# A conditioned adapter and nine-expert MoE on eight cores: a seeded y bank, down products four halves behind, two more halves split

## The chip, the cores and the metric

One Trainium2 chip, eight NeuronCores. Every core runs the same program on its own 8 of the 64 batch rows (256 tokens), with no exchange between cores. The metric is device time in microseconds of the slowest core; lower is better.

## What is computed

Per batch row a language id picks an adapter; its layer-normed output is added to x. Then eight experts and a shared one, each a gated feed-forward layer, are weighted and added. Cut to what matters (B=64, S=32, D=128, A=32, L=10, E=8, F=512):

```python
h = relu(x @ W1[lang] + b1[lang])
y = x + h @ W2[lang] + b2[lang]
normed = (y - mean(y)) * rsqrt(var(y) + 1e-5)
x = x + normed * gamma[lang] + beta[lang]
outs = [silu(x @ Wg[e]) * (x @ Wu[e]) @ Wd[e] for e in range(8)]
shared = silu(x @ Sg) * (x @ Su) @ Sd
x = x + (1 - sg) * sum_e(p[e] * outs[e]) + sg * shared
```

## The kernel before

The program is written per engine, in the order in which each engine runs it, with semaphores between them; there is no scheduler. So an instruction whose wait is not over holds everything behind it on its engine.

**Front.** SyncE (SP) loads `small_in` (x with the features on the partitions, W1, and small tables), then `w2_in`, then the expert weights, nine times 512 KB (`gu_raw`, gate and up) and nine times 256 KB (`dn_raw`, down). While they travel TensorE (PE) runs 16 dummy matmuls (`busy(WARM)`). All ten languages' adapters are computed as one matrix of 320 rows in three blocks (`hidden`); `push_away` adds a huge negative number to the rows of the other languages, so that the Relu clears them. ScalarE (ACT) does the Relu of blocks 0 and 2 (L271), VectorE (DVE) that of block 1 (L351). `y` lies token-major in two PSUM banks, one per group t of 128 tokens: `token_major(t)` (L479) puts x there by a matmul with the identity, and `adapted(t)` (L490) adds three blocks of `hid @ w2`. DVE then takes the statistics (`normalise`, L361 and L363) and subtracts the mean and multiplies by gamma (`centre`, L368); GpSimd (POOL) takes the power -1/2 (`rstd`, L243); DVE makes a diagonal of it (`diagonal`, L373); and PE turns the whole back to feature-major in `plus_norm(t)` (L504), on top of beta and x (`plus_beta`). Three dummy matmuls (`busy(FILL)`) stand between `plus_norm(0)` and `plus_norm(1)`. ACT copies the result out as `x2T` (L306).

**Experts.** Nine experts are cut in two halves each of 256 hidden features, 18 halves g in all, and a half is 512 columns (two blocks of 256 tokens). Per half PE computes gate and up, ACT takes `silu` of gate (L277), DVE multiplies it by up (`product`, L394) into `h`, and PE adds `down` of it to one bank that collects all halves, `down_ps`. The up product reads `xs`, the input already scaled by the expert's weight. In the chain of waits a plain fp32 matmul of 256 columns is two pieces of 0.22 us, an fp32r one is one piece of 0.12 us. From expert 1 on, gate and up are three fp32r products of operands split into a high and a low part (`three`, L522 to L524). The high part is a copy by ACT (`gu_hi` L283, `xs_hi` L287, `dn_hi` L292, `h_hi` L299), the low part a subtraction on DVE (`gu_lo` L390, `dn_lo` L407, `h_lo` L413), and for `xs_lo` on POOL (L258, for expert 1 on DVE, L386). `down` is split in the same way for the halves listed in `SPLIT`; the others run plain fp32 (L576).

**What sets the order.** In step g PE runs gate(g), up(g) and down(g - LAG), with LAG = 3. gate(g) waits for product(g - 3), since there are three banks for gate and for up; product(g) waits for down(g - 5), since there are five buffers for h; a split down waits for its `h_lo` and `dn_lo`. ACT and DVE make `h_hi` and `h_lo` of half g - 1 in their step g. The scaled inputs `xs` are made by DVE for expert 0 and by POOL for the others, those of experts 1 and 2 as soon as `x2T` is there (L247), the later ones as the halves go by (L254).

Of the kernel before, what the change touches and what calls it, by code (L numbers as in the profile page):

```python
# [18 lines left out]

def adapter_moe(nc, small, w2, tables, gate_up, down, outT):  # L20

# [24 lines left out]

    NP, NH, NW = 3, 5, 5
    LAG = 3
    WARM, FILL = 16, 3

    SPLIT = [4, 5, 6, 7, 8, 9, 10, 11, 12, 13, 14, 15, 16]
    SPLIT_DOWN = sorted({g // HALVES for g in SPLIT})
    NS = 3

    ctx = ExitStack()
    with ctx:
# [6 lines left out]
        def sem(name):  # L63
            return ctx.enter_context(nc.semaphore(name))
# [7 lines left out]
        small_in = sb("small_in", [P, small.shape[1]])  # L72
        x_in, w1_in, gates_in, b1_in, lang_bits, shared_in = (small_in[:, a:z] for a, z in zip(at, at[1:]))
        w2_in = sb("w2_in", [P, KA, D])
        tables_in = sb("tables_in", [P, 2, D])
# [48 lines left out]
        s_small = sem("s_small")  # L124
        s_w2 = sem("s_w2")
        s_tables = sem("s_tables")
        s_gu = [sem(f"s_gu{e}") for e in range(EX)]
# [99 lines left out]
        def _(pool):  # L227
# [17 lines left out]
            pool.wait_ge(s_x2T, TT)  # L245
            for e in (1, 2):
                nc.gpsimd.tensor_tensor(by_batch(xs[:, e, :]), by_batch(x2T[:, :]), each_token(coef[:, e, :]),  # L247
                                        ALU.mult).then_inc(s_xs_pool, 1)
            for g in range(G - 4):
# [3 lines left out]
                if half == 0 and e + 3 < EX:  # L253
                    nc.gpsimd.tensor_tensor(by_batch(xs[:, e + 3, :]), by_batch(x2T[:, :]), each_token(coef[:, e + 3, :]),  # L254
                                            ALU.mult).then_inc(s_xs_pool, 1)
                elif half == 1:
                    pool.wait_ge(s_xshi, e + 2)
                    nc.gpsimd.tensor_tensor(xs_lo[:, e + 2, :], xs[:, e + 2, :], xs_hi[:, e + 2, :].bitcast(F32),  # L258
                                            ALU.subtract).then_inc(s_xslo_pool, 1)

        @block.scalar
        def _(act):
# [22 lines left out]
            def input_high(e):  # L285
                act.wait_ge(s_xs_pool, e)
                nc.scalar.activation(xs_hi[:, e, :], xs[:, e, :], ACT.Copy).then_inc(s_xshi, 1)  # L287
# [21 lines left out]
            weight_high(1, 0)  # L309
            weight_high(1, 1)  # L310
            silu_of(0)
            input_high(1)
            silu_of(1)
            input_high(2)
            weight_high(2, 0)
            weight_high(2, 1)
            for g in range(2, G):
# [6 lines left out]
                if half == 1 and e + 1 in SPLIT_DOWN:  # L324
                    down_high(e + 1)
                if half == 0 and e + 2 < EX:
                    input_high(e + 2)
                if e + 2 < EX:
                    weight_high(e + 2, half)

        @block.vector
        def _(dve):
# [95 lines left out]
            for g in range(2, G - 1):  # L428
                product_of(g)
                if split_half(g - 1) is not None:  # L430
                    h_low(g - 1)
                e, half = divmod(g, HALVES)
                if half == 0 and e in SPLIT_DOWN:
                    down_low(e)
                if e + 2 < EX:
                    weight_low(e + 2, half)
            h_low(G - 2)
            dve.wait_ge(s_down, G - NH)
# [9 lines left out]
        def _(pe):  # L448
# [5 lines left out]

            busy(WARM)

            pe.wait_ge(s_small, 16)
# [15 lines left out]
            push_away(2)  # L473
            pe.wait_ge(s_ident, 1)
            def tok(t):
                return slice(t * P, (t + 1) * P)

            def token_major(t):
                nc.tensor.matmul(y_ps[t][:, 0:D], x_in[:, tok(t)], ident[:, :], start=True, stop=False)  # L479

            def adapted(t):

                for i in range(KA):
# [7 lines left out]
                mm.then_inc(s_y, 1)  # L491

# [20 lines left out]
            adapted(1)  # L513
            gamma_of(1)
            plus_beta(0)
            plus_beta(1)
            plus_norm(0)
            busy(FILL)
            plus_norm(1)
# [96 lines left out]

INPUTS = ["small", "w2", "tables", "gate_up", "down"]

# [39 lines left out]
```

## Time and profile before

| what | value |
|---|---|
| median of 3 runs | 56.71 us (56.61 to 56.78) |
| the profiled execution's own time | 56.29 us |
| its span on the slowest core (core 0) | 54.5 us; the others 53.5 to 54.4 us |
| granted TensorE clock, mean of every core | 1.000 |
| PE / PEld busy | 92% / 86% of the span |
| DVE / ACT / POOL busy | 75% / 65% / 28% |
| DMA | 7.84 MB, all weights there by slice 21 of 40 |

The span runs from the first to the last instruction of a core; the 1.8 us between it and the execution's own time lie around it. "Busy" of PE is from the start of a matmul to its modelled end, and neighbouring matmuls overlap, so a step's cost is read from the distance between starts. The chain of work that ended last is followed back from the last instruction; pieces of it are cut at the end of the piece before, so on PE it runs some 0.2 us behind the starts in the timeline.

### The profile page before, as it was taken

To read this page: it belongs to the slowest core of one execution; us is meant where nothing else is said; L and a number is where in the kernel's file an instruction comes from. 1 tells how busy PE (TensorE), PEld (TensorE's weight loads), DVE (VectorE), ACT (ScalarE), POOL (GpSimd) and SP (SyncE) were. 2 spreads that over 40 slices of the span, in tenths; PEclk is the share of its full clock that TensorE was granted. 3 is DMA by queue.
4 is the path that set the end of the run, shared out by engine and by line. 5 is a ranking of instruction groups with operands and counts; after the bars stand their busy time and mean duration, and the time that the engine had idled before them with its cause. 6 is when DMAs were issued, how large, how long until landed. Compare 5 with 4: busy or idle time off the path is not lost.

```text
span 54.5 us, 1350 instructions; the slowest of 8 cores (53.5 to 54.5 us)
## 1 busy us (share of the span) xinstructions
PE 50.2 (92%) x374; PEld 46.7 (86%) x374; DVE 40.9 (75%) x79; ACT 35.2 (65%) x71; POOL 15.1 (28%) x28
## 2 busy tenths in 40 slices
PE   1996999999999999999999999999999999999900
PEld 1663789779889999999999999999999999999700
DVE  0202664828999999998999999999999988578030
ACT  0064062239999958499799899999989564680000
POOL 3820001608595635052240414424015000000000
DMA  0299999999989999999810000000000000000002
GB/s 0 33 250 270 229 289 302 329 286 313 305 292 365 322 355 274 305 387 341 319 54 14 0 0 6 0 0 0 0 0 0 12 0 0 0 0 6 0 0 96
DMA packets 3051, 7.84 MB, mean 144 GB/s; under 512 B 346, under 2 KB 612, under 8 KB 3044
## 3 DMA queue, kind: packets, MB, share of 16 engines
q1 hardware_dynamic: 3024, 7.74, 45.4%
q8 instruction: 3, 0.05, 0.5%
q14 instruction: 4, 0.03, 0.3%
q10 hardware_dynamic: 20, 0.01, 0.1%
HBM read 7.62 MB, written 0.13 MB: 142 GB/s over the span
## 4 chain that ended last, share of the span: by engine, by line
PE 86%; DMA 7%; issue 1%; DVE 1%; DVEq 0%
PE down_ps L576 8%; DMA small_in<-in_small 7%; PE up_ps L522 7%; PE gate_ps L522 7%; PE gate_ps L523 7%; PE gate_ps L524 7%; PE up_ps L524 7%; PE up_ps L523 7%; PE down_ps L524 6%; PE down_ps L522 6%; PE down_ps L523 6%; PE gate_ps L531 3%; PE up_ps L550 3%; PE gate_ps L460 3%; PE up_ps L490 2%; PE gate_ps L490 1%
## 5 line engine op out<-in xcount | busy, mean ns | idle before, releaser
L277 ACT ACTIVATE silu<-gate_ps 128x512 f32<-128x512 f32 x18 | 10.7, 596 | 4.3 <-PE gate_ps L524 4.1
L394 DVE TENSOR_TENSOR h<-up_ps,silu 128x512 f32<-128x512 f32 (+1 forms) x18 | 12.0, 669 | 1.3 <-ACT silu L277 1.2
L390 DVE TENSOR_TENSOR gu_lo<-gu_raw,gu_hi 128x512 fp32r<-128x512 f32 x16 | 11.7, 739 | 0.2
L522 PE MATMUL gate_ps<-x2T_hi,gu_hi 128*128 128x256 f32 x32 | 9.9, 311 | 0.0
L283 ACT ACTIVATE gu_hi<-gu_raw 128x512 fp32r<-128x512 f32 x16 | 9.8, 622 | 0.0
L413 DVE TENSOR_TENSOR h_lo<-h,h_hi 128x512 fp32r<-128x512 f32 x13 | 9.1, 699 | 0.3 <-issue 0.3
L523 PE MATMUL gate_ps<-x2T_hi,gu_lo 128*128 128x256 f32 x32 | 9.0, 280 | 0.0
L524 PE MATMUL gate_ps<-x2T_lo,gu_hi 128*128 128x256 f32 x32 | 8.9, 278 | 0.0
L522 PE MATMUL up_ps<-xs_hi,gu_hi 128*128 128x256 f32 x31 | 8.8, 283 | 0.0
L258 POOL TENSOR_TENSOR xs_lo<-xs,xs_hi 128x256 fp32r<-128x256 f32 x7 | 5.8, 835 | 10.5 <-ACT silu L277 10.5
L524 PE MATMUL up_ps<-xs_lo,gu_hi 128*128 128x256 f32 x31 | 8.7, 281 | 0.0
L523 PE MATMUL up_ps<-xs_hi,gu_lo 128*128 128x256 f32 x31 | 8.6, 279 | 0.0
L299 ACT ACTIVATE h_hi<-h 128x512 fp32r<-128x512 f32 x13 | 8.1, 624 | 0.5 <-DVE h L394 0.5
L524 PE MATMUL down_ps<-h_lo,dn_hi 128*128 128x256 f32 x26 | 7.4, 283 | 0.0
L523 PE MATMUL down_ps<-h_hi,dn_lo 128*128 128x256 f32 x26 | 7.3, 282 | 0.0
L522 PE MATMUL down_ps<-h_hi,dn_hi 128*128 128x256 f32 x26 | 7.3, 282 | 0.0
L254 POOL TENSOR_TENSOR xs<-x2T,coef 128x256 f32<-128x256 f32 x6 | 4.6, 770 | 6.6 <-ACT silu L277 5.2
L523 PEld LDWEIGHTS gate_ps<-x2T_hi,gu_lo 128*128 128x128 f32 x32 | 6.1, 190 | 0.1
L522 PEld LDWEIGHTS gate_ps<-x2T_hi,gu_hi 128*128 128x128 f32 x32 | 6.1, 189 | 0.1
L524 PEld LDWEIGHTS gate_ps<-x2T_lo,gu_hi 128*128 128x128 f32 x32 | 6.0, 189 | 0.0
L522 PEld LDWEIGHTS up_ps<-xs_hi,gu_hi 128*128 128x128 f32 x31 | 5.8, 188 | 0.1
L524 PEld LDWEIGHTS up_ps<-xs_lo,gu_hi 128*128 128x128 f32 x31 | 5.8, 188 | 0.0
(95 smaller groups left out, 87.7 us busy)
## 6 DMA issues: line engine op xcount, KB each, us to landing
gu_raw<-in_gate_up SPq DMA_DIRECT2D x9, 512.0 KB, 11.0
dn_raw<-in_down SPq DMA_DIRECT2D x9, 256.0 KB, 14.4
small_in<-in_small SPq DMA_DIRECT2D x1, 329.5 KB, 3.9
w_in<-in_w SPq DMA_DIRECT2D x1, 192.0 KB, 4.0
outT<-result SPq DMA_DIRECT2D x1, 128.0 KB, 1.7
tables_in<-in_tables ACTq DMA_DIRECT2D x1, 10.0 KB
```

What stands on the lines that cost most here:

```text
L254: nc.gpsimd.tensor_tensor(by_batch(xs[:, e + 3, :]), by_batch(x2T[:, :]), each_token(coef[:, e + 3, :]), ALU.mult).then_inc(s_xs_pool, 1)
L258: nc.gpsimd.tensor_tensor(xs_lo[:, e + 2, :], xs[:, e + 2, :], xs_hi[:, e + 2, :].bitcast(F32), ALU.subtract).then_inc(s_xslo_pool, 1)
L277: nc.scalar.activation(silu[:, g % NP, :], gate_ps[g % NP][:, :], ACT.Silu).then_inc(s_silu, 1)
L283: nc.scalar.activation(gu_hi[:, e % NW, m, :], gu_raw[:, e, m, :], ACT.Copy).then_inc(s_whi, 1)
L299: nc.scalar.activation(h_hi[:, n % NS, :], h[:, g % NH, :], ACT.Copy).then_inc(s_hhi, 1)
L390: nc.vector.tensor_tensor(gu_lo[:, e % NW, m, :], gu_raw[:, e, m, :], gu_hi[:, e % NW, m, :].bitcast(F32), ALU.subtract).then_inc(s_wlo, 1)
L394: nc.vector.tensor_tensor(h[:, g % NH, cols], up_bank(g, k)[:, cols], silu[:, g % NP, cols], ALU.mult).then_inc(s_h, 1)
L413: nc.vector.tensor_tensor(h_lo[:, n % NS, :], h[:, g % NH, :], h_hi[:, n % NS, :].bitcast(F32), ALU.subtract).then_inc(s_hlo, 1)
L522: nc.tensor.matmul(ps, a_hi, b_hi, start=first, stop=False)
L523: nc.tensor.matmul(ps, a_lo, b_hi, start=False, stop=False)
L524: return nc.tensor.matmul(ps, a_hi, b_lo, start=False, stop=last)
L576: mm = nc.tensor.matmul(down_ps[:, 0:N], dn_raw[:, e, d], h[:, g % NH, k * N:(k + 1) * N], start=g == 0 and k == 0, stop=g == G - 1 and k ...
```

## The change

Eight edits in one:

- A second, token-major copy of x (`xtok`, 128 KB) is loaded as the third transfer of SP's queue. ACT copies it into the two `y` banks (L283 of the new file) after two dummy matmuls of 128 columns have opened those banks; the two identity matmuls go.
- `adapted` runs blocks 0 and 1 for both token groups, then block 2 for both, and gamma follows.
- DVE takes the statistics of both token groups before it centres the first.
- The three dummy matmuls between the two `plus_norm` go.
- `xs` of expert 1 moves from POOL to DVE; POOL's first `xs` waits for half 0, and its later work is dealt to the halves anew. On ACT `xs_hi` of expert 1 goes ahead of the first `silu`.
- `LAG` is 4; `NH` (buffers of h) 6; `NS` (buffers of split h) 4.
- `h_hi` and `h_lo` are made two halves behind (`LATER`), on DVE after `gu_lo` instead of ahead of it.
- Halves 2 and 3 (expert 1) join `SPLIT`: `dn_hi`, `dn_lo`, `h_hi` and `h_lo` for them, and fp32r downs.

```diff
-    NP, NH, NW = 3, 5, 5
-    LAG = 3
-    WARM, FILL = 16, 3
-    SPLIT = [4, 5, 6, 7, 8, 9, 10, 11, 12, 13, 14, 15, 16]
+    NP, NH, NW = 3, 6, 5
+    LAG, LATER = 4, 2
+    WARM = 16
+    SPLIT = [2, 3, 4, 5, 6, 7, 8, 9, 10, 11, 12, 13, 14, 15, 16]
...
-    NS = 3
+    NS = 4
...
             sp.dma_start(w2_in[:, :, :], w2).then_inc(s_w2, 16)
+            sp.dma_start(xtok_in[:, :, :], xtok).then_inc(s_xtok, 16)
...
             act.wait_ge(s_small, 16)
+            act.wait_ge(s_xtok, 16)
+            for t in range(TT):
+                act.wait_ge(s_warm, t + 1)
+                nc.scalar.activation(y_ps[t][:, 0:D], xtok_in[:, t, :], ACT.Copy).then_inc(s_base, 1)
...
-                if split_half(g - 1) is not None and g < G - 1:
-                    h_high(g - 1)
+                if split_half(g - LATER) is not None and g < G - 1:
+                    h_high(g - LATER)
...
             normalise(0)
+            normalise(1)
             centre(0)
-            normalise(1)
...
-            nc.vector.tensor_tensor(by_batch(xs[:, 0, :]), by_batch(x2T[:, :]), each_token(coef[:, 0, :]), ALU.mult).then_inc(s_xs, 1)
+            for e in (0, 1):
+                nc.vector.tensor_tensor(by_batch(xs[:, e, :]), by_batch(x2T[:, :]), each_token(coef[:, e, :]),
+                                        ALU.mult).then_inc(s_xs, 1)
...
                 product_of(g)
-                if split_half(g - 1) is not None:
-                    h_low(g - 1)
                 e, half = divmod(g, HALVES)
-                if half == 0 and e in SPLIT_DOWN:
-                    down_low(e)
                 if e + 2 < EX:
                     weight_low(e + 2, half)
+                if split_half(g - LATER) is not None:
+                    h_low(g - LATER)
+                if half == (0 if e == EX - 1 else 1) and e in SPLIT_DOWN:
+                    down_low(e)
...
             busy(WARM)
+            for t in range(TT):
+                nc.tensor.matmul(y_ps[t][:, 0:D], filler[:, 0:P], filler[:, 0:D], start=True, stop=False).then_inc(s_warm, 1)
...
-            token_major(0)
-            token_major(1)
+            pe.wait_ge(s_base, TT)
             pe.wait_ge(s_w2, 16)
-            adapted(0)
+            adapted(0, (0, 1))
+            adapted(1, (0, 1))
+            adapted(0, (2,))
+            adapted(1, (2,))
...
-            busy(FILL)
```

On PE, between `push_away` of the last block and `gamma_of(1)`, the rows read before (up_ps and gate_ps are the two y banks, and in the L494 rows gamma's):

```order
L479 MATMUL up_ps<-ident,small_in 128x128 [waits s_ident]
L479 MATMUL gate_ps<-ident,small_in 128x128
L490 MATMUL up_ps<-w_in,hid 128x128 [waits s_w2,s_hid]
L490 MATMUL up_ps<-w_in,hid 128x128 [waits s_hid_mid]
L490 MATMUL up_ps<-w_in,hid 128x128 [waits s_hid,s_hid_b2]
L494 MATMUL up_ps<-tables_in,onehot 128x128 [waits s_tables,s_onehot]
L490 MATMUL gate_ps<-w_in,hid 128x128 [waits s_hid]
L490 MATMUL gate_ps<-w_in,hid 128x128 [waits s_hid_mid]
L490 MATMUL gate_ps<-w_in,hid 128x128 [waits s_hid,s_hid_b2]
```

and now:

```order
L510 MATMUL up_ps<-w_in,hid 128x128 [waits s_base,s_w2,s_hid]
L510 MATMUL up_ps<-w_in,hid 128x128 [waits s_hid_mid]
L510 MATMUL gate_ps<-w_in,hid 128x128 [waits s_hid]
L510 MATMUL gate_ps<-w_in,hid 128x128 [waits s_hid_mid]
L510 MATMUL up_ps<-w_in,hid 128x128 [waits s_hid,s_hid_b2]
L510 MATMUL gate_ps<-w_in,hid 128x128 [waits s_hid,s_hid_b2]
L515 MATMUL up_ps<-tables_in,onehot 128x128 [waits s_tables,s_onehot]
```

The identity matmuls are gone; the first bank now completes after five matmuls of `adapted` instead of three, the second straight after it.

On DVE, the statistics, the centring and the diagonals of both token groups, before:

```order
L361 BN_STATS stats<-up_ps 128x6 [waits s_third,s_y]
L363 BN_AGGR moments<-stats 128x2 [waits s_stats]
L368 SCALAR_TENSOR_TENSOR centered<-up_ps,moments,gamma_tok 128x128 [waits s_moments,s_gamma]
L361 BN_STATS stats<-gate_ps 128x6 [waits s_y]
L363 BN_AGGR moments<-stats 128x2 [waits s_stats]
L373 TENSOR_SCALAR diag<-ident,rstd 128x128 [waits s_ident,s_rstd]
```

and now:

```order
L380 BN_STATS stats<-up_ps 128x6 [waits s_third,s_y]
L382 BN_AGGR moments<-stats 128x2 [waits s_stats]
L380 BN_STATS stats<-gate_ps 128x6 [waits s_y]
L382 BN_AGGR moments<-stats 128x2 [waits s_stats]
L387 SCALAR_TENSOR_TENSOR centered<-up_ps,moments,gamma_tok 128x128 [waits s_moments,s_gamma]
L392 TENSOR_SCALAR diag<-ident,rstd 128x128 [waits s_ident,s_rstd]
```

The first centring has moved behind the second group's statistics.

On DVE, steps 4 and 5 of the loop over halves, before:

```order
L394 TENSOR_TENSOR h<-up_ps,silu 128x512 [waits s_silu,s_up]
L407 TENSOR_TENSOR dn_lo<-dn_raw,dn_hi 128x512 [waits s_dhi]
L390 TENSOR_TENSOR gu_lo<-gu_raw,gu_hi 128x512 [waits s_whi]
L394 TENSOR_TENSOR h<-up_ps,silu 128x512 [waits s_down,s_silu,s_up]
L413 TENSOR_TENSOR h_lo<-h,h_hi 128x512 [waits s_hhi]
L390 TENSOR_TENSOR gu_lo<-gu_raw,gu_hi 128x512 [waits s_whi]
```

and now:

```order
L413 TENSOR_TENSOR h<-up_ps,silu 128x512 [waits s_silu,s_up]
L409 TENSOR_TENSOR gu_lo<-gu_raw,gu_hi 128x512 [waits s_whi]
L432 TENSOR_TENSOR h_lo<-h,h_hi 128x512 [waits s_hhi]
L413 TENSOR_TENSOR h<-up_ps,silu 128x512 [waits s_silu,s_up]
L409 TENSOR_TENSOR gu_lo<-gu_raw,gu_hi 128x512 [waits s_whi]
L432 TENSOR_TENSOR h_lo<-h,h_hi 128x512 [waits s_hhi]
L426 TENSOR_TENSOR dn_lo<-dn_raw,dn_hi 128x512 [waits s_dhi]
```

`h_lo` (now of half g - 2) has moved behind `gu_lo`, and there is one of it in step 4 too, which had none.

## Rows read from the trace of the kernel before

**Rows 1.** The page: chain that ended last, shares of the span by engine.

```profile
PE 86%; DMA 7%; issue 1%; DVE 1%; DVEq 0%
```

**Rows 2.** Timeline of core 0, front: start us, us, engine, line, operation, [idle before].

```profile
1.48 0.42 SPq L206 DMA_DIRECT2D w_in<-in_w  x1
...
5.08 1.40 PE L460 MATMUL gate_ps<-small_in 128*128 128x256 f32 x4 [0.42 <-DMA small_in<-in_small]
...
6.69 0.47 ACT L271 ACTIVATE hid<-gate_ps,small_in 128x256 f32<-128x256 f32 x1 [1.97 <-PE gate_ps L464]
...
7.34 0.47 ACT L271 ACTIVATE hid<-up_ps,small_in 64x256 f32<-64x256 f32 x1 [0.18 <-PE up_ps L464]
...
7.52 0.99 PE L490 MATMUL up_ps<-w_in,hid 128*128 128x128 f32 x6
...
8.62 0.30 DVE L361 BATCH_NORM_STATS2 stats<-up_ps 128x6 f32<-128x128 f32 x1 [0.88 <-PE up_ps L490]
...
9.03 0.20 DVE L363 BATCH_NORM_AGGREGATE moments<-stats 128x2 f32<-128x9 f32 x1
```

**Rows 3.** The same timeline, second token group's statistics to the first gates.

```profile
10.06 0.20 DVE L363 BATCH_NORM_AGGREGATE moments<-stats 128x2 f32<-128x9 f32 x1
...
10.24 0.29 DVE L373 TENSOR_SCALAR diag<-ident,rstd 128x128 f32<-128x128 f32 x1
10.40 0.55 POOL L243 TENSOR_TENSOR rstd<-moments,neg_half 128x1 f32<-128x1 f32 x1 [0.48 <-DVE moments L363]
10.44 0.34 DVE L368 SCALAR_TENSOR_TENSOR centered<-gate_ps,moments,gamma_tok 128x128 f32<-128x128 f32 x1
...
11.07 0.29 DVE L373 TENSOR_SCALAR diag<-ident,rstd 128x128 f32<-128x128 f32 x1 [0.28 <-POOL rstd L243]
11.22 0.28 ACT L306 ACTIVATE x2T<-down_ps 128x128 f32<-128x128 f32 x1 [1.21 <-PE down_ps L504]
...
11.50 0.46 PE L504 MATMUL spare_ps<-diag,centered 128*128 128x128 f32 x2
...
11.79 1.96 PE L531 MATMUL gate_ps<-x2T,gu_raw 128*128 128x128 f32 x16
```

**Rows 4.** Chain that ended last, in order of time: start us, us, what.

```profile
7.69 0.83 PE up_ps L490 x6
...
8.75 0.67 PE gate_ps L490 x6
...
16.19 0.31 PE up_ps L522
```

**Rows 5.** DMA issues: out<-in, queue, KB each, us from issue to landing.

```profile
w_in<-in_w SPq DMA_DIRECT2D x1, 192.0 KB, 4.0
```

**Rows 6.** Chain in order of time: first gate matmul of steps 6 to 8; down(4).

```profile
23.92 0.12 PE gate_ps L522
...
26.20 0.12 PE gate_ps L522
...
27.61 0.12 PE down_ps L522
...
28.33 0.12 PE gate_ps L522
```

**Rows 7.** Timeline of POOL and DVE, where expert 1 begins.

```profile
12.47 1.62 POOL L247 TENSOR_TENSOR xs<-x2T,coef 128x256 f32<-128x256 f32 x2 [1.52 <-ACT x2T L306]
...
12.94 0.67 DVE L420 TENSOR_TENSOR x2T_lo<-x2T,x2T_hi 128x256 fp32r<-128x256 f32 x1
...
15.16 0.84 DVE L386 TENSOR_TENSOR xs_lo<-xs,xs_hi 128x256 fp32r<-128x256 f32 x1
```

**Rows 8.** Timeline of DVE: product of half 2; neighbours in steps 11, 12.

```profile
18.74 0.68 DVE L394 TENSOR_TENSOR h<-up_ps,silu 128x512 f32<-128x512 f32 x1
...
36.12 0.68 DVE L390 TENSOR_TENSOR gu_lo<-gu_raw,gu_hi 128x512 fp32r<-128x512 f32 x1
36.72 0.68 DVE L394 TENSOR_TENSOR h<-up_ps,silu 128x512 f32<-128x512 f32 x1
```

More of the change, by code:

```diff
@@ L17, with adapter_moe @@
 CORES = 8
-def adapter_moe(nc, small, w2, tables, gate_up, down, outT):
+def adapter_moe(nc, small, xtok, w2, tables, gate_up, down, outT):
     D, N = outT.shape
@@ L73, in adapter_moe @@
         x_in, w1_in, gates_in, b1_in, lang_bits, shared_in = (small_in[:, a:z] for a, z in zip(at, at[1:]))
+        xtok_in = sb("xtok_in", [P, TT, D])
         w2_in = sb("w2_in", [P, KA, D])
@@ L125, in adapter_moe @@
         s_w2 = sem("s_w2")
+        s_xtok = sem("s_xtok")
+        s_warm = sem("s_warm")
+        s_base = sem("s_base")
         s_tables = sem("s_tables")
@@ L245, in _, with scale_input, input_low @@
             pool.wait_ge(s_x2T, TT)
-            for e in (1, 2):
+            def scale_input(e):
                 nc.gpsimd.tensor_tensor(by_batch(xs[:, e, :]), by_batch(x2T[:, :]), each_token(coef[:, e, :]),
                                         ALU.mult).then_inc(s_xs_pool, 1)
-            for g in range(G - 4):
+            def input_low(e):
+                pool.wait_ge(s_xshi, e)
+                nc.gpsimd.tensor_tensor(xs_lo[:, e, :], xs[:, e, :], xs_hi[:, e, :].bitcast(F32),
+                                        ALU.subtract).then_inc(s_xslo_pool, 1)
+            for g in range(G - 3):
                 e, half = divmod(g, HALVES)
@@ L252, in _ @@
                 pool.wait_ge(s_up, g + 1)
[L253 to L259, printed above, removed]
+                if g == 0:
+                    scale_input(2)
+                elif half == 1 and e + 3 < EX:
+                    scale_input(e + 3)
+                elif half == 0:
+                    input_low(e + 1)
         @block.scalar
@@ L285, in input_high @@
             def input_high(e):
-                act.wait_ge(s_xs_pool, e)
+                if e == 1:
+                    act.wait_ge(s_xs, 2)
+                else:
+                    act.wait_ge(s_xs_pool, e - 1)
                 nc.scalar.activation(xs_hi[:, e, :], xs[:, e, :], ACT.Copy).then_inc(s_xshi, 1)
@@ L310, in _ @@
             weight_high(1, 1)
+            input_high(1)
             silu_of(0)
-            input_high(1)
             silu_of(1)
-            input_high(2)
             weight_high(2, 0)
             weight_high(2, 1)
+            input_high(2)
             for g in range(2, G):
                 if g == G - 1:
+                    h_high(g - LATER)
                     h_high(g - 1)
                 silu_of(g)
-                if split_half(g - 1) is not None and g < G - 1:
-                    h_high(g - 1)
+                if split_half(g - LATER) is not None and g < G - 1:
+                    h_high(g - LATER)
                 e, half = divmod(g, HALVES)
-                if half == 1 and e + 1 in SPLIT_DOWN:
-                    down_high(e + 1)
-                if half == 0 and e + 2 < EX:
+                if half == 0 and e in SPLIT_DOWN:
+                    down_high(e)
+                if half == 1 and e + 2 < EX:
                     input_high(e + 2)
@@ L429, in _ @@
                 product_of(g)
[L430 to L431 removed]
                 e, half = divmod(g, HALVES)
[L433 to L434 removed]
                 if e + 2 < EX:
                     weight_low(e + 2, half)
+                if split_half(g - LATER) is not None:
+                    h_low(g - LATER)
+                if half == (0 if e == EX - 1 else 1) and e in SPLIT_DOWN:
+                    down_low(e)
+            h_low(G - 3)
             h_low(G - 2)
@@ L473, in _, with adapted @@
             push_away(2)
-            pe.wait_ge(s_ident, 1)
             def tok(t):
                 return slice(t * P, (t + 1) * P)
[L478 to L483, printed above, removed]
+            def adapted(t, units):
+                for i in units:
                     if i == 1:
@@ L490, in adapted @@
                     mm = nc.tensor.matmul(y_ps[t][:, 0:D], hid[:, i, tok(t)], w2_in[:, i, :], start=False, stop=i == KA - 1)
-                mm.then_inc(s_y, 1)
+                if i == KA - 1:
+                    mm.then_inc(s_y, 1)
             def gamma_of(t):
@@ L512, in _ @@
             gamma_of(0)
-            adapted(1)
             gamma_of(1)
+            pe.wait_ge(s_ident, 1)
             plus_beta(0)
@@ L614, in build_program @@
     return nc
-INPUTS = ["small", "w2", "tables", "gate_up", "down"]
+INPUTS = ["small", "xtok", "w2", "tables", "gate_up", "down"]
 def kernel(**inputs):
@@ L650 @@
         arrays = {"small": np.concatenate([a["x"][own].reshape(per * S, D).T, w1, *rows], axis=1), **common}
+        arrays["xtok"] = a["x"][own].reshape(per * S // P, P, D).transpose(1, 0, 2)
         in_maps.append({f"in_{name}": np.ascontiguousarray(arrays[name]) for name in INPUTS})
```

## The prediction

> **What bounds the kernel now.** I read four views, from coarse to fine. The chain of waits by engine gives TensorE 86% of the span [rows 1], so only what PE does, or waits for, can move the end. The chain in order of time and the timeline show where PE waits: hardly anywhere after 11.8 us, but several times before. In the front PE finishes the adapter's last matmuls, then DVE and POOL take over: statistics, the power, the diagonal, and only then PE's second `plus_norm` and the first gates [rows 2, 3]. The reader should see two waits there. The first statistics begin at 8.62 after 0.88 us of idle DVE, released by PE [rows 2]. The second diagonal begins at 11.07, released by POOL's `rstd` (10.40 to 10.95), which had waited for the moments that ended at 10.26 [rows 3]. The DMA issues and DVE's timeline I read last, for how a third transfer would queue and how tightly DVE is filled behind PE.
>
> **The seeded y banks.** Removed are two identity matmuls, four passes of 0.11 us (0.67 over 6, [rows 4]), 0.44 us of PE. The first pass of `adapted`, at 7.52 now [rows 2], cannot simply move up by that: block 0's Relu ends at 6.69 + 0.47 = 7.16, and about 0.22 lies between such an end and the matmul (I take this from block 2: its Relu ends at 7.81, its matmul was due at 7.97, and the chain charges the first six passes 0.83 where the next six cost 0.67 [rows 2, 4]). So the passes start at 7.38 and run without that stall. The first bank is now complete with the tenth pass: 7.38 + 9 x 0.11 = 8.37, plus 0.28 for a pass to end, 8.65; DVE follows 0.10 later, at 8.75. That is **0.13 later** than 8.62. The second bank is complete at 8.59 + 0.28 = 8.87 instead of 9.42 (the end of the second chain piece, [rows 4]).
>
> What is added: two dummy matmuls of 128 columns, beside the wait for `small_in` (PE sits idle 0.42 us there, [rows 2]), cost nothing on this core. Two ScalarE copies into PSUM are not in the trace; the nearest row is the 128x128 copy out of PSUM, 0.28 us [rows 3]. They lie in ACT's 1.97 us of idle time ahead of the Relu at 6.69 [rows 2], if the new load is there. It is queued behind `w2_in`, which lands at 1.48 + 4.0 = 5.5 [rows 2, 5]. `small_in` was there by 5.08, so 192 KB took at least 0.4 us; 128 KB more put the landing at 5.8 to 6.0. Copies from 6.0 end near 6.5, so 0.2 us of cover is left. The weights behind it arrive some 0.4 us later.
>
> **Statistics ahead of the centring.** All spacings are those of [rows 2, 3]. First statistics 8.75, aggregate 0.41 later at 9.16 to 9.36; second statistics 0.18 behind it, 9.34; second aggregate 0.40 later, 9.74 to 9.94, where it ends at 10.26 now. POOL's second `rstd` follows 0.14 later, 10.08 to 10.63 (its first, from 9.50, is done by 10.05). DVE meanwhile does centring, diagonal, centring from 9.92 and is free at 10.66; the second diagonal waits for POOL until 10.75 instead of 11.07. `plus_norm(1)`, 0.43 behind, starts at 11.18 instead of 11.50. But the first diagonal, at 10.19, gains only 0.05, so `x2T` of the first token group ends at 11.45 instead of 11.50, and the first gates need that: 11.45 + 0.2 = 11.65, against 11.79. PE's order no longer decides there; the first copy out does. **Front: -0.15.** Bounds: -0.32 if the gates can follow `plus_norm(1)` as closely as now, +0.13 if the later first statistics pass through whole. The three dummy matmuls between the two `plus_norm` stood in a wait; taking them out gains nothing.
>
> **xs of expert 1 from POOL to DVE.** In the chain one matmul of up(2) takes 0.31 where its like takes 0.12 [rows 4, 6]: PE waits 0.2 us for `xs_lo` of expert 1. That subtraction took 0.84 us for 256 columns, where 512 take 0.68 later, and it starts late: from `x2T_lo` at 12.94 to 15.16 DVE spent 2.22 us on `x2T_lo` (256 columns) and two `gu_lo` (512), which at the later spacing of 0.60 for 512 would be about 1.5 [rows 7, 8]. POOL's two first `xs` run beside the beginning of that stretch (12.47 to 14.09). They go: one to DVE for about 0.35, one behind half 0. DVE starts 0.3 earlier, pays 0.35 and loses most of the slowing: `xs_lo` starts near 14.5 and, even at 0.84, ends half a microsecond before up(2) asks for it near 15.85. **-0.20**, bounds -0.20 and 0.
>
> The Trainium skill (SBUF — State Buffer, "Who interferes with whom") says that a DVE instruction with two SBUF inputs and a GpSimd one that reads SBUF exclude each other for the whole instruction, whichever came first; the 0.84 agrees with a hold, not with a whole one. By that rule POOL's `xs` of expert 2, which now starts just as `xs_lo` is due, could hold it for its whole length, the stall would stay, and the sum would be 0.45 instead of 0.65.
>
> **Halves 2 and 3 split.** A step with a plain fp32 down lasts 26.20 - 23.92 = 2.28, one with a split down 28.33 - 26.20 = 2.13 [rows 6]. Two steps: **-0.30**. This is PE work on the chain, with little doubt, as long as the split operands are there in time.
>
> **Are they? LAG 4, LATER 2.** DVE gets two `h_lo` and one `dn_lo` more, at 0.60 from start to start [rows 8]. Its steady load is seven instructions for two halves, 4.20, against PE's 4.26: nothing to spare, so a delay is not made up until the last experts. I count from product 2, at 18.74 now [rows 8]: `h_lo` of half 4 is the fourteenth instruction behind it in the new order, so it ends at 18.74 + 14 x 0.60 + 0.68 = 27.8 at worst. PE needs it for down(4), now at 27.61 in the chain, in future behind gate and up of half 8 (1.41 more, [rows 6]) and 0.65 earlier by the gains above: 28.4, in starts 28.2. Cover: 0.35 us if product 2 comes no earlier, some 1.5 if POOL's relief brings it forward as I expect. ACT has two `h_hi` and one `dn_hi` more and no wait on the chain. The sixth h buffer and fourth split buffer go with the longer lag. At the tail four split downs instead of three stand between up(17) and the last down, so the last products get 0.7 us more cover. All this costs nothing.
>
> **Sum.** -0.15 - 0.20 - 0.30 = -0.65 us. The profiled execution's 56.29 (span 54.5, 1.8 around it) becomes 55.64; it lies 0.42 under the median of the runs, so against 56.71 I forecast **56.06**.
>
> **Rivals.**
>
> *The seed comes late.* ACT's two copies stand ahead of the Relus, so every 0.1 us by which `xtok` lands after about 6.2 moves the whole front by 0.1. For it: the estimate of its landing leaves only 0.2. Against: 128 KB behind a 192 KB load that took about half a microsecond. Landing at 6.5 gives 56.4, at 6.85 nothing is left. 15%.
>
> *DVE becomes the bound* (slower). Place: `h_lo` ahead of each split down from half 4 on. Price: if instructions are 0.65 apart instead of 0.60, and product 2 no earlier, PE waits 14 x 0.05 - 0.35 = 0.35 at down(4), and 7 x 0.65 - 4.26 = 0.29 in each of the five pairs of halves after it, 1.8 in all: 57.9. It decides from 0.60 + 0.35/14 = 0.625 on. For it: the 0.84 of [rows 7] shows how one instruction can swell. Against: 0.60 in the steady rows, and most of POOL's work leaves the beginning. 9%.
>
> *The clock falls* (slower). Without the dummy matmuls PE does nothing for about 0.6 and 0.35 us around the first `plus_norm`. The trace shows PE, after 0.42 us of idle, taking 1.40 for four passes at 5.08 [rows 2], where four of 256 columns at the later pace (twice the 0.11 of 128 columns, [rows 4]) would be 0.88: part of it ran at the lower of its two levels, 1.2 and not 2.4 GHz. If it fell back there, the first gates (1.96, [rows 3]) would last up to twice as long: 56.06 + 1.8 = 57.9. Against: the gaps are about as short as that one, and PE works on both sides of them. 5%. The Trainium skill (TensorE: Matmul & The Clock Gate, "Why this matters for your kernels") warns of idle gaps between bursts of matmuls.
>
> *The parts cancel*: later first statistics, a remaining stall at `xs_lo`, only the split left, within 0.3% of now, which is about what a measurement of this kernel can tell from no change: 56.6. 5%.
>
> **How the numbers follow.** My forecast has 66%. Its own range: everything at its best is -0.32 - 0.20 - 0.30 = -0.82, and up to 0.25 more if the two added dummy matmuls let the clock rise sooner at 5.08 (up to half of the 0.52 lost in those four passes): 55.6. At its worst, +0.13 + 0 - 0.30, it is 56.54. I give 55.6 to 56.6, which leaves out the two slower rivals and a part of the late seed. Faster by over 0.3% (under 56.54): 66 + 10 of the late seed + 1 of DVE's case = 77%. Same: 5 + 5 + 2 = 12%. Slower: 6 + 5 = 11%.
>
> **What would show it.** Right: the first copies on ACT near 6.0 and the Relu still at 6.7; DVE's first statistics near 8.75 and the second aggregate ending near 9.95; second diagonal near 10.75; gates at 11.65; no 0.31 piece in up(2); steps of 2.13 from down(2) on, and no PE wait for DVE in the chain. Wrong: an ACT wait for `xtok` that reaches past 6.2, gates later than 11.8, PE waiting for `h_lo` or for products, or matmuls of the first gates more than 0.11 apart.

## The result, and the profile after

The changed kernel takes **60.8 us** (60.04 to 61.69, 6 runs) against 56.62 (56.28 to 56.78, 6 runs): 1.068 times as long, interval 1.058 to 1.079. The forecast was 56.06.

Where TensorE's granted clock falls, every matmul is longer, so cores are compared at the same granted clock below. In the changed kernel's profiled execution it fell to 0.81 from about 20 us on, on every core; a core's mean over the whole span is then some 0.87. By that mean it fell in 44 of the 48 core-runs of the changed kernel (one core in one run; 8 cores, 6 runs), and in the profiled execution of the kernel before on no core. First the page of the changed kernel on its slowest core: the clock in tenths over 40 slices, the chain by engine, the DMA issues.

```profile
PEclk9999999999999988888888888888888888888888
...
PE 77%; DMA 10%; DVE 2%; issue 2%; SPq 1%; ACT 1%; POOL 1%; DVEq 0%; ACTq 0%; POOLq 0%
...
w_in<-in_w SPq DMA_DIRECT2D x1, 192.0 KB, 3.5
xtok_in<-in_xtok SPq DMA_DIRECT2D x1, 128.0 KB, 6.2
```

PE had 86% of the chain [rows 1]; the DMA at the head of the chain had 7% and has 10%, and it is now the new load. The cores of the same execution:

```profile
core 3: 60.2 us, clock 0.877
core 4: 58.0 us, clock 0.878
```

The front of core 3 in the chain (start us, us, what), then that of core 4 in the timeline:

```profile
1.95 6.15 DMA xtok_in<-in_xtok
8.45 0.27 ACT gate_ps L283
8.72 0.40 ACT hid L286
...
13.53 2.02 PE gate_ps L553 x16
```

```profile
6.34 0.28 ACT L283 ACTIVATE up_ps<-xtok_in 128x128 f32<-128x128 f32 x1 [1.62 <-DMA xtok_in<-in_xtok]
...
6.75 0.46 ACT L286 ACTIVATE hid<-gate_ps,small_in 128x256 f32<-128x256 f32 x1
...
8.81 0.30 DVE L380 BATCH_NORM_STATS2 stats<-up_ps 128x6 f32<-128x128 f32 x1 [1.32 <-PE up_ps L510]
...
9.71 0.20 DVE L382 BATCH_NORM_AGGREGATE moments<-stats 128x2 f32<-128x9 f32 x1
...
10.73 0.28 DVE L392 TENSOR_SCALAR diag<-ident,rstd 128x128 f32<-128x128 f32 x1
...
11.62 2.02 PE L553 MATMUL gate_ps<-x2T,gu_raw 128*128 128x128 f32 x16
```

The seed is x in token-major form, `xtok`. On core 4 it lands at 6.20 and the front runs as forecast (8.75, 9.94 for the aggregate's end, 10.75, 11.65). On core 3 it lands at 8.10, ACT's Relus wait behind its copies, and the gates start 1.9 later. Over the eight cores the landing goes from 5.77 to 8.10, and the gates from 11.23 to 13.53; in the kernel before, the gates went from 10.85 to 11.79. From the first Relu's start to the gates every core now takes 4.87 to 4.89, where every core took 5.10 or 5.11 before. But on six of the eight cores that Relu starts straight behind the second seed copy, also on core 1, where the seed landed at 5.80.

Behind the gates core 4 again, by windows (window, PE busy, granted clock, DMA share, GB/s) and by the first gate matmuls of three steps in the chain:

```profile
18.00:20.00 2.00, 2.00 (x17) 1.00 1.03 339
20.00:22.00 2.00, 2.00 (x16) 0.84 1.01 328
24.00:26.00 2.00, 2.00 (x18) 0.81 0.99 366
```

```profile
27.89 0.13 PE gate_ps L544
...
30.29 0.13 PE gate_ps L544
...
32.69 0.13 PE gate_ps L544
```

A step takes 2.40 where 2.13 was counted on [rows 6]; PE was busy throughout, ahead of the fall and behind it, and on no core does a DVE instruction between 20 and 45 us take more than 0.69. 0.81 of 2.4 GHz is some 1.95 GHz, not the lower of the two levels.

### The profile page after: what moved, and what is told of

It reads as the page before. It is cut to its first block, busy times and chain, and to the rows that moved or that the text cites. A ratio compares the mean times of both kernels' runs of the same rounds, so it can differ in the third digit from the quotient of the medians.

```text
span 60.2 us, 1370 instructions; the slowest of 8 cores (57.7 to 60.2 us)
## 1 busy us (share of the span) xinstructions
PE 54.3 (90%) x373; PEld 50.7 (84%) x373; DVE 41.9 (70%) x83; ACT 37.0 (61%) x76; POOL 16.0 (27%) x27
## 4 chain that ended last, share of the span: by engine, by line
PE 77%; DMA 10%; DVE 2%; issue 2%; SPq 1%; ACT 1%; POOL 1%; DVEq 0%; ACTq 0%; POOLq 0%
DMA xtok_in<-in_xtok 10%; PE gate_ps L545 7%; PE gate_ps L546 7%; PE gate_ps L544 7%; PE up_ps L546 7%; PE up_ps L545 7%; PE up_ps L544 7%; PE down_ps L546 7%; PE down_ps L545 7%; PE down_ps L544 7%; PE down_ps L598 5%; PE gate_ps L553 3%; PE up_ps L572 3%; PE up_ps L510 2%; POOL rstd L249 1%
## 5 line engine op out<-in xcount | busy, mean ns | idle before, releaser
L258 POOL TENSOR_TENSOR xs_lo<-xs,xs_hi 128x256 fp32r<-128x256 f32 x7 | 8.0, 1144 | 12.5 <-PE up_ps L546 12.5
L432 DVE TENSOR_TENSOR h_lo<-h,h_hi 128x512 fp32r<-128x512 f32 x15 | 10.2, 686 | 0.1
L317 ACT ACTIVATE h_hi<-h 128x512 fp32r<-128x512 f32 x15 | 9.3, 625 | 0.0
L544 PE MATMUL down_ps<-h_hi,dn_hi 128*128 128x256 f32 x30 | 9.1, 304 | 0.0
L545 PE MATMUL down_ps<-h_hi,dn_lo 128*128 128x256 f32 x30 | 9.1, 304 | 0.0
L546 PE MATMUL down_ps<-h_lo,dn_hi 128*128 128x256 f32 x30 | 9.1, 304 | 0.0
L544 PEld LDWEIGHTS gate_ps<-x2T_hi,gu_hi 128*128 128x128 f32 x32 | 6.9, 214 | 0.1
L546 PEld LDWEIGHTS gate_ps<-x2T_lo,gu_hi 128*128 128x128 f32 x32 | 6.8, 214 | 0.0
L546 PEld LDWEIGHTS up_ps<-xs_lo,gu_hi 128*128 128x128 f32 x31 | 6.7, 215 | 0.0
L545 PEld LDWEIGHTS up_ps<-xs_hi,gu_lo 128*128 128x128 f32 x31 | 6.7, 215 | 0.0
```

What stands on the lines that cost most here:

```text
L258: nc.gpsimd.tensor_tensor(xs_lo[:, e, :], xs[:, e, :], xs_hi[:, e, :].bitcast(F32), ALU.subtract).then_inc(s_xslo_pool, 1)
L317: nc.scalar.activation(h_hi[:, n % NS, :], h[:, g % NH, :], ACT.Copy).then_inc(s_hhi, 1)
L432: nc.vector.tensor_tensor(h_lo[:, n % NS, :], h[:, g % NH, :], h_hi[:, n % NS, :].bitcast(F32), ALU.subtract).then_inc(s_hlo, 1)
L544: nc.tensor.matmul(ps, a_hi, b_hi, start=first, stop=False)
L545: nc.tensor.matmul(ps, a_lo, b_hi, start=False, stop=False)
L546: return nc.tensor.matmul(ps, a_hi, b_lo, start=False, stop=last)
```

## The experiments

They ran in five sets, each on a chip of its own and beside runs of the kernel before. The chips are numbered 1 to 5 here; whether the chip of the first measurement is one of them isn't on record. The table counts as fallen the core-runs at a mean clock under 0.95, and gives the median span of the cores at 0.99 and over and of those that fell (their number in brackets). Four core-runs of e7 lie between, at 0.97 with spans of 58.6 to 59.2, and are in neither column.

| chip | kernel | clock fell | span, clock 1.00 | span, fallen |
|---|---|---|---|---|
| 1 | before | 28 of 56 | 54.5 (28) | 59.3 (28) |
| 1 | e1 change's front | 26 of 32 | 54.4 (6) | 59.3 (26) |
| 1 | e2 change's back | 18 of 48 | 55.35 (30) | 58.65 (18) |
| 1 | e3 no seed | 28 of 32 | 55.45 (4) | 58.4 (28) |
| 1 | e4 xtok second | 26 of 32 | 55.5 (6) | 58.75 (26) |
| 2 | before | 66 of 88 | 54.3 (22) | 59.2 (66) |
| 2 | e5 before, no dummies | 52 of 64 | 54.15 (12) | 59.2 (52) |
| 2 | e6 change, dummies back | 46 of 48 | 56.45 (2) | 59.0 (46) |
| 2 | e7 change | 48 of 64 | 55.6 (12) | 59.0 (48) |
| 2 | e8 back, `xs_lo` reads nothing | 22 of 32 | 53.7 (10) | 58.4 (22) |
| 3 | before | 14 of 56 | 54.2 (42) | 59.0 (14) |
| 3 | e9 back, POOL aligned | 10 of 32 | 54.55 (22) | 58.8 (10) |
| 3 | e10 back again | 18 of 40 | 55.6 (22) | 58.55 (18) |
| 3 | e11 front again | 32 of 48 | 54.35 (16) | 59.3 (32) |
| 3 | e12 change again | 34 of 48 | 56.1 (14) | 58.9 (34) |
| 4 | before | 4 of 184 | 54.2 (180) | 58.55 (4) |
| 4 | e13 no dummies | 0 of 96 | 54.2 (96) | none |
| 4 | e14 statistics first | 24 of 64 | 54.0 (40) | 58.5 (24) |
| 4 | e15 passes | 6 of 96 | 54.4 (90) | 59.3 (6) |
| 4 | e16 front, no seed | 30 of 64 | 54.0 (34) | 58.45 (30) |
| 5 | before | 174 of 184 | 54.1 (10) | 58.7 (174) |
| 5 | e17 statistics first, pause | 92 of 96 | 54.0 (4) | 58.7 (92) |
| 5 | e18 change, old statistics | 96 of 96 | none | 58.9 (96) |

**Chip 1: halves of the change.** e1: the seed, the passes, the statistics first and no dummies on the old back. e2: the back on the old front. e3: the change, the identity matmuls for the seed. e4:

```diff
+            sp.dma_start(xtok_in[:, :, :], xtok).then_inc(s_xtok, 16)
             sp.dma_start(w2_in[:, :, :], w2).then_inc(s_w2, 16)
-            sp.dma_start(xtok_in[:, :, :], xtok).then_inc(s_xtok, 16)
```

> The change's front alone (seeded y banks, adapted in units, both statistics ahead of the centring, no dummy matmuls between the two plus_norm); LAG, SPLIT, xs and all else as before. Theory S (the seed's load lands late and holds the Relus): the landing lies 0.5 to 3 us behind w2's and differs from core to core, the first gates start late by as much, the time is 1 to 2 us over before, at a granted clock of 1.00. Theory CF (the front provokes the lower clock, because PE stops for about 2 us and then starts hard): 0.81 granted from about 20 us on, 59 us or more. Theory CB (the back provokes it): 1.00 here.

> The change's back alone (LAG 4, LATER 2, NH 6, NS 4, halves 2 and 3 split, xs of expert 1 on DVE, POOL's and ACT's new order); the front with identity matmuls, statistics and dummy matmuls as before. Theory CB (longer stretches of fp32r products while the weights still arrive provoke the lower clock): 0.81 granted from about 20 us on, 59 to 60 us. Theory CF: 1.00 granted, and the time is before's less 0.5 (0.2 for the stall at up(2), 0.3 for the two split halves), about 56.1.

> The change without the seed: no xtok load, identity matmuls again, all else as changed. Theory S with CF: no late landing, 1.00 granted, about 56.1 us. Theory CB: 0.81 granted, about 59 us, some 1.5 less than the change.

> The change with xtok loaded ahead of w2 instead of behind it. Theory S: xtok then lands within 0.6 us of small_in, ACT's copies are done ahead of the Relus, and it is w2, now third, that lands late and holds the same matmuls: little gained unless w2's larger packets fare better. Clock: 0.81 under CB; 1.00 under CF only if PE no longer stops for 2 us.

At clock 1.00 the back alone costs 0.85 and the front alone nothing; the whole change without its seed costs as much as the back. In e4 xtok lands by 5.4, but now w2, third in the queue, is late (up to 8.02): in both orders it was the third load that came late. In all four the slowest core is one whose clock fell, so the times, 60.58 to 61.68 beside 61.26 of the kernel before, tell little.

**Chip 2: the dummy matmuls, and POOL's reads.** e5 takes `busy(FILL)` out of the kernel before, e6 puts it back into the changed one, e7 is the change. e8 is e2 with

```diff
-                nc.gpsimd.tensor_tensor(xs_lo[:, e, :], xs[:, e, :], xs_hi[:, e, :].bitcast(F32),
-                                        ALU.subtract).then_inc(s_xslo_pool, 1)
+                nc.gpsimd.memset(xs_lo[:, e, :].bitcast(F32), 0.0).then_inc(s_xslo_pool, 1)
```

> The kernel before, less the three dummy matmuls between the two plus_norm; nothing else. On the chip of the first experiments 28 of 56 core-runs of the kernel before fell to a granted clock of 0.81 for the later two thirds, and 26 to 28 of 32 of the three kernels without the dummy matmuls. Theory C (the dummy matmuls keep the clock up, their removal lets it fall): clearly more cores at a mean clock near 0.86 here than in the runs of the kernel before beside it, 80% or more against about half where the chip is the same, and the time 0.5 to 1 us longer. Rival (the chip and the run decide, the dummy matmuls nothing): the two shares agree within a quarter, the times within 1%. Where a core stays at 1.00 both expect its span within 0.2 us of before's 53.4 to 55.0.

> The changed kernel with the three dummy matmuls put back between the two plus_norm. Theory C: fewer cores at a mean clock near 0.86 than in the changed kernel beside it (about half against 80% or more). Rival (chip and run decide): the same share within a quarter. Where a core stays at 1.00 both expect 55 to 57.5 us of span, as in the changed kernel, since the late seed and DVE's collision with POOL are still there.

> The changed kernel itself, beside the two above on one chip. If the chip decides the clock, the kernel before falls on it too in about half of the core-runs or more and the ratio is under 1.02; if the kernel decides, the kernel before stays at 1.00 and the ratio is about 1.07, as first measured. Cores at 1.00 in both: 1 to 3 us longer than in the kernel before, 1 of it from DVE, the rest from the seed where it lands late.

> The back of the change on the front of the kernel before, with POOL's subtraction for xs_lo replaced by a memset of the same 256 columns, which writes SBUF but reads nothing; the low part of the scaled input is left out of the products of experts 2 to 8. Theory D (a DVE subtraction is held up while POOL reads SBUF, which makes DVE 4.7 us per two halves against PE's 4.24): the DVE instruction of 1.1 to 1.23 us beside POOL's subtraction returns to 0.68, the pieces of 0.30 to 0.36 us at every second down on PE go to 0.12, and a core at clock 1.00 has a span of 53.2 to 54.3 where the same back with the subtraction had 54.7 to 55.9. Rival (POOL's write port or mere number of DVE instructions): some instructions stay above 0.9, the pieces stay near 0.35 and the span near 55.

Here the kernel before falls too, and no difference can be told: 61.21 against 61.59, ratio 1.003 (0.989 to 1.017). With the dummies put back the share is no lower (46 of 48), and without them in the kernel before about the same. At clock 1.00 the change costs 1.3 (on chip 3, e12, 1.9). Core 2 of e7 kept 1.00; its DVE and POOL timelines (of `h`, `gu_lo`, `h_lo`, `dn_lo`, and of `xs_lo` and `xs`):

```profile
24.66 1.23 DVE L426 TENSOR_TENSOR dn_lo<-dn_raw,dn_hi 128x512 fp32r<-128x512 f32 x1
25.81 0.68 DVE L413 TENSOR_TENSOR h<-up_ps,silu 128x512 f32<-128x512 f32 x1
26.41 0.68 DVE L409 TENSOR_TENSOR gu_lo<-gu_raw,gu_hi 128x512 fp32r<-128x512 f32 x1
27.01 1.10 DVE L432 TENSOR_TENSOR h_lo<-h,h_hi 128x512 fp32r<-128x512 f32 x1
...
28.64 0.68 DVE L409 TENSOR_TENSOR gu_lo<-gu_raw,gu_hi 128x512 fp32r<-128x512 f32 x1
29.24 1.23 DVE L432 TENSOR_TENSOR h_lo<-h,h_hi 128x512 fp32r<-128x512 f32 x1
```

```profile
24.55 0.78 POOL L258 TENSOR_TENSOR xs_lo<-xs,xs_hi 128x256 fp32r<-128x256 f32 x1 [1.40 <-ACT silu L292]
26.61 0.95 POOL L253 TENSOR_TENSOR xs<-x2T,coef 128x256 f32<-128x256 f32 x1 [1.28 <-ACT silu L292]
28.79 1.12 POOL L258 TENSOR_TENSOR xs_lo<-xs,xs_hi 128x256 fp32r<-128x256 f32 x1 [1.23 <-ACT silu L292]
```

and its chain, at up(2) and at the downs of three steps:

```profile
16.17 0.12 PE up_ps L544
...
30.61 0.35 PE down_ps L544
...
33.02 0.36 PE down_ps L544
...
35.37 0.35 PE down_ps L544
```

The 0.31 at up(2) [rows 4] is gone. But a subtraction on DVE that starts behind POOL's instruction takes 1.10 to 1.23 instead of 0.68, and PE waits 0.23 at the down of a step, 2.4 from one to the next. The ends tell how it is held: POOL's three instructions end at 25.33, 27.56 and 29.91, the three subtractions at 25.89, 28.11 and 30.47, each 0.55 or 0.56 later. So DVE gets on only when POOL is done. The cores of e7, e10 and e12 at 0.99 and over, twelve in their profiled executions, have 72 such instructions between 22 and 46 us, and each ends 0.54 to 0.56 behind POOL's; the twelve fallen cores beside them have none. It goes the other way too: POOL's instruction of 28.79, behind a `gu_lo` that ends at 29.32, takes 1.12 and ends 0.59 after it. In e8 POOL's `xs_lo` only writes (its `xs` still reads), and where it stands beside a subtraction nothing swells:

```profile
34.87 0.69 DVE L416 TENSOR_TENSOR dn_lo<-dn_raw,dn_hi 128x512 fp32r<-128x512 f32 x1
...
35.20 0.31 POOL L253 MEMSET xs_lo<- 128x256 f32 x1 [1.96 <-PE up_ps L537]
```

On core 1 of that execution `xs`, which reads, starts at 22.98 for 0.62, and the `h_lo` of 23.00 takes 1.14. All its cores had fallen clocks, where DVE has room; the cores of its other runs at 1.00 give the price, 53.7 against 55.35 and 55.6 of the same back with the reads (on chips 1 and 3): 1.65 to 1.9.

**Chip 3: POOL aligned, and the halves once more.** e9 is e2 with POOL's instruction held until DVE reaches the product:

```diff
+                if g > 2:
+                    f, past = divmod(g - 1, HALVES)
+                    if past == 1 and f in SPLIT_DOWN:
+                        pool.wait_ge(s_dlo, SPLIT_DOWN.index(f) + 1)
+                    elif split_half(g - 1 - LATER) is not None:
+                        pool.wait_ge(s_hlo, split_half(g - 1 - LATER) + 1)
```

> The back of the change on the front of the kernel before, with one edit on POOL: from half 3 on, its instruction of a half also waits for the last DVE instruction ahead of that half's product (the dn_lo or h_lo behind the half before), so that it starts beside the product, which reads PSUM, and not in the middle of two subtractions, which read SBUF twice. Theory D (POOL's reads hold DVE's subtractions): the DVE instruction of 1.1 to 1.23 us goes, with at most 0.15 us left on one of them, as in the kernel before; pieces at the second down from 0.35 back to about 0.12; cores at clock 1.00 have a span of 53.3 to 54.2, about 0.6 under the kernel before (54.3 to 54.5) and 1.2 to 1.6 under the same back without the edit (55.35). Rival (DVE is simply full with three instructions more): the span stays at 55 and over. Where the granted clock falls to 0.81 both expect some 58.5.

> The back of the change on the front of the kernel before, as in the second experiment, beside the others on one chip. If this chip holds the kernel before at 1.00: theory B (the back, with its longer stretch of fp32r products ahead of the first down and two more split downs, lets the clock fall) expects most cores at a mean clock of 0.86 to 0.88 and 58 to 59 us of span; theory F (the front does) expects 1.00 and 55.4. If the chip lets the kernel before fall too, this run says nothing of the clock; undisturbed cores at 54.7 to 55.9 again.

> The front of the change on the back of the kernel before, as in the first experiment, beside the others on one chip. If this chip holds the kernel before at 1.00: theory F expects most cores at a mean clock of 0.86 to 0.88; theory B expects 1.00, with spans of 53.7 to 55.9 by how late the seed lands on each core. If the kernel before falls too: shares alike within a quarter, and nothing is told apart.

> The changed kernel itself, beside the others on one chip. If the kernel before stays at 1.00: 44 of 48 core-runs low as first measured, ratio about 1.07. If it does not: ratio within 1.00 to 1.02, as on the chip of the second call, and the first measured 1.07 is mostly what the chip's clock did.

One of the product's two inputs is in PSUM, and beside POOL it keeps its 0.68; the `gu_lo` behind it is held for the rest of POOL's instruction. Core 7 of e9, POOL and DVE:

```profile
24.83 0.74 POOL L253 TENSOR_TENSOR xs_lo<-xs,xs_hi 128x256 fp32r<-128x256 f32 x1 [1.96 <-DVE dn_lo L423]
```

```profile
24.54 0.68 DVE L410 TENSOR_TENSOR h<-up_ps,silu 128x512 f32<-128x512 f32 x1
25.23 0.88 DVE L406 TENSOR_TENSOR gu_lo<-gu_raw,gu_hi 128x512 fp32r<-128x512 f32 x1
```

At 1.00 that takes 1.05 off the back (55.6 to 54.55), not the 1.2 to 1.6 expected, and leaves it 0.35 over the kernel before: the holds are shorter, not gone, and one `h_lo` of 1.23 (at 30.35) is left. Its time, 60.46 beside 60.95, is again that of fallen cores. The two kernels with the new front fell in 66 of 96 core-runs here, those with the old one in 42 of 128. With chip 1 that is 146 of 192 against 88 of 232, with the seed or without it and with either back. On chip 2 the difference is smaller, 94 of 112 (e6, e7) against 88 of 120 (before, e8).

**Chip 4: the front's edits one by one**, on the kernel before: e13 without `busy(FILL)`; e14 the statistics first; e15 the order of the passes; e16 all three.

```diff
             normalise(0)
-            centre(0)
             normalise(1)
+            centre(0)
```

> The kernel before less the three dummy matmuls between the two plus_norm. If their absence is what lets the clock fall more often: a share of core-runs near 0.86 about twice that of the kernel before beside it (on the two chips that told fronts apart: old front 38%, new front 76%), the two kernels of one edit on DVE's or PE's order staying at the lower share. If not: the share of the kernel before, within a quarter. Undisturbed cores within 0.2 us of the kernel before either way. If the kernel before falls on three cores of four here, nothing is told apart.

> The kernel before with both token groups' statistics ahead of the first centring; the dummy matmuls stay. If this edit carries the clock: the higher share here (about 76%), the lower one in the two others of one edit. It leaves PE idle for some 0.4 us ahead of the first plus_norm, where the kernel before works on. Undisturbed cores: by the prediction's working the second diagonal comes 0.2 to 0.3 us earlier and the first 0.2 later, so the gates and the span move by less than 0.2 us either way.

> The kernel before with the adapter's passes dealt blocks 0 and 1 for both token groups, then block 2 for both, gamma behind. If this edit carries the clock: the higher share here alone. Undisturbed cores: the first statistics begin 0.5 us later than before (four passes more ahead of them, 0.44), the second ones no earlier than behind the first, so the gates come 0.1 to 0.4 later and the span is that much longer.

> All three edits of the front together, without the seed (identity matmuls stay), on the back of the kernel before. Any theory that puts the clock in the front expects the higher share here (28 of 32 in the third experiment, with the back of the change); if only chance made the shares differ, the share is that of the kernel before. Undisturbed cores: 53.7 to 55 us.

On this chip the clock of the kernel before fell in 2 of 23 runs, e14 in 8 of 8 and e16 in 8 of 8, e13 never (56.44, ratio 0.998, 0.996 to 1.001), e15 in 3 of 12 (1.004, 1.001 to 1.007). So the edit that brings the fall here is the statistics ahead of the centring. Cores 0 and 4 of e14:

```profile
core 0: 58.3 us, clock 0.874
...
core 4: 53.7 us, clock 1.000
```

What it does to the clock isn't shown. One thing that it does to PE: at up(2) the first matmul starts 0.24 behind the last gate matmul in the kernel before, in e13 and e15 too, and 0.12 behind it in e14, so a short pause in the stream of fp32r products is gone. Against that as the cause: the backs of chips 1 and 3 (e2, e9, e10), without the pause, fell in 46 of 120 core-runs and the kernel before beside them in 42 of 112, though on chip 3 alone it was 28 of 72 against 14 of 56.

**Chip 5: is it the pause?** e17 is e14 with

```diff
             weight_low(1, 1)
+            nc.vector.tensor_copy(spare_copy[:, :], x_in[:, 0:P])
             input_low(1)
```

and e18 is the change with `centre(0)` ahead of `normalise(1)` again.

> The kernel before with the statistics first, and one more DVE copy of 128 columns ahead of xs_lo of expert 1, so that PE pauses at up(2) for some 0.1 to 0.2 us as it does in the kernel before. Theory S (the unbroken run of fp32r products through up(2) lets the clock fall): the share of core-runs near 0.86 to 0.88 goes back to that of the kernel before beside it. Theory T (the statistics order does it in the front, whatever happens at up(2)): the share stays clearly higher, as the 24 of 64 against 4 of 184 of the last call. If the kernel before falls on most cores here, nothing is told apart.

> The changed kernel with the statistics order of the kernel before put back; all else of the change stays, no pause at up(2). Theory T: the share of low core-runs is about that of the kernel before beside it, and where all cores stay at 1.00 the time is 57.7 to 59 us, 1 to 2 over the kernel before, from DVE's collision and the late seed. Theory S: most core-runs low as in the changed kernel (44 of 48 when first measured), about 60.5 to 61.5 us.

On this chip the kernel before fell in 174 of 184 core-runs, so neither question is answered. e18 says what the change is worth with all clocks down and the old order of the statistics: 61.48 against 61.27, ratio 1.006 (1.002 to 1.009).

No version beat both kernels: e14 and e16 have the shortest spans at 1.00 (54.0, with all the work in), and their clock falls.

## Why the prediction was wrong

- **Front, -0.15.** From the Relu on the mechanism held: core 4's times are within 0.1 of those forecast, the gates follow the Relu 0.2 sooner on every core, e14 and e16 gain 0.2 at 1.00, and the dummies cost and gain nothing (e13). The step that failed is "128 KB more put the landing at 5.8 to 6.0". Three cores landed at 5.77 to 5.80, three at 6.73 to 6.86, one at 6.20 and one at 8.10. On core 3 w2 had landed at 4.98, so the 128 KB behind it took 3.1 where about half a microsecond was counted. This is the rival of the late seed, 15%; its rule of 1:1 holds (core 3 against core 4: 1.90 later, gates 1.91 later), and it holds from 5.8 on, not from 6.2 (core 1: 0.40 earlier, gates 0.39 earlier). The cover of 0.2 was read on core 0, whose Relu at 6.69 was the latest; on the eight cores it started at 5.74 to 6.69. So on most of them the seed had no cover even at 6.0, and core 4's agreement is in part luck.
- **xs of expert 1 to DVE, -0.20, and two halves split, -0.30.** Both happened: there is no piece at up(2), and between fallen cores, where DVE has room, the back is 0.45 to 0.65 shorter than the kernel before (e10, e2), e9 0.2 and e8, which leaves the low part of xs out, 0.8.
- **"All this costs nothing."** This failed. I saw DVE at 4.20 against PE's 4.26 and took 0.60 from start to start from the kernel before, where most of POOL's instructions begin within 0.15 of a product. In the new order DVE runs behind the events that release POOL (in e7 POOL starts at 28.79, the product of that half at 30.99), POOL falls into the subtractions, and two halves take DVE 4.75 (products of e2 at 32.48 and 37.23). That is 0.68 an instruction, past the 0.625 from which my second rival (9%) was to decide; its price, 0.29 for two halves, was 0.49. Net +0.85 to +1.4 where -0.50 was summed. Which of the edits puts DVE behind, LAG 4, `LATER` or the three instructions more, wasn't taken apart.
- The Trainium skill (SBUF — State Buffer, "Who interferes with whom") has a DVE instruction with two SBUF inputs contend with a GpSimd one that reads SBUF, and not with one that only writes. The traces agree with both: 1.23 beside a read, 0.69 beside a memset. I had weighed that rule at one place only, `xs_lo` of expert 1, and there it didn't show (0.42 on all eight cores). And I had misread it in the kernel before, where I took the 0.84 of `xs_lo` [rows 7] for something less than a whole hold. POOL's instruction beside it ends at 15.72, and `xs_lo` at 16.00, 0.28 later, half of the 0.55 that 512 columns take: it was held to POOL's end.

```profile
14.77 0.95 POOL L254 TENSOR_TENSOR xs<-x2T,coef 128x256 f32<-128x256 f32 x1 [0.68 <-PE up_ps L550]
```

- **"The clock falls", 5%.** I put it at the gates, to the lower level, from the dummies' removal. It came at 20 us, to 0.81, to the end, and not from the dummies as far as e5, e6 and e13 show. On core 4 the span is 58.0 against 54.4 before: gates 0.07 earlier, 46.4 instead of 42.7 behind them. That is 3.67 more, and it is the clock's, less what up(2) and the split halves gain: behind the fall no DVE instruction is held and PE's steps are 2.40 throughout. At 1.00 the change takes 44.0 there (core 2 of e7: 55.7, gates at 11.71), and that 1.3 is DVE's. The two don't add, since PE slowed to 4.80 for two halves leaves DVE on time. Core 3 has the late seed on top, 1.9.
- The Trainium skill (TensorE: Matmul & The Clock Gate, "Seeing it yourself") tells of a limiter at 13/16 of the clock, 1.95 GHz, as a third state, with many cores busy. The level agrees with 0.81. That it takes a whole die does not: in e14's profile the four cores of one die fell, but in e10's cores 2 and 3 alone (0.863, the other six at 1.00).
- **Left open:** how the statistics order acts on the clock; whether that is what happened on the chip of the first measurement, where the change was not taken apart. That chip held the clock of the kernel before (56.28 to 56.78 in six runs), as chip 4 did, but the whole change didn't run on chip 4. So the larger part of the 4.2 us is traced to the granted clock, and not to the edit that brings its fall.

## What to carry to other kernels

An engine filled to within 2% of the bound is not free: a row's 0.60 belongs to the order of the other engines around it, so after reordering one, read again who reads SBUF beside whom. When an instruction is longer than its like, compare its end with the end of the instruction beside it on the other engine. A cover read on one core is not the cover of the other seven: the load put third in the queue landed at 8.0 to 8.1 on the worst core in both orders, so let nothing on the path stand behind such a load. Before a gain of 1% is believed, look at the granted clock of every core, and compare at the same one.

## What the runs showed of the hardware

- The clock falls by pairs: in 824 pairs of cores 0 and 1, 2 and 3, 4 and 5, 6 and 7 both fell under 0.95 or neither. Something else hit four core-runs of e7 one by one: a mean of 0.97 and a span of 58.6 to 59.2, the other core of the pair at 1.00 with 55.3 to 55.8. What it is isn't shown.
- It depends on the chip, or on the hour, as no chip was used twice: the same kernel before fell in 4 of 184 core-runs on one and in 174 of 184 on another. A fall costs a core of it 4.4 to 4.9 us of 54.
- A small reordering on DVE, which moves the two diagonals by 0.14 us and takes 0.12 out of PE's pause at up(2), took it from 4 of 184 to 24 of 64.
- A 128x512 subtraction on DVE, 0.68 us alone, ends 0.54 to 0.56 us behind the end of a POOL instruction that reads SBUF and started ahead of it (72 of 72 on twelve cores).
